# Local attention in a stack of transformer layers: one matmul over 160 keys for each pair of heads, or four blocks of 32 queries and 64 keys

## The diff under test

Scores are made for each window of 32 queries and its 64 keys, so a group of two heads has four matmuls with 32 columns of weights each, written to 32 partitions of PSUM; all 16 heads of a tile fill two banks of 512 columns. The masks of a whole bank go in first, by one matmul. A tile has two maximum operations, sixteen exponentials (one for each head, 64 columns, its negated maximum as bias, its sum by accum_out), eight transposes as two units (PT0, PT1), and thirty-two weighing matmuls, which run after the loop's next tile has begun. V0 and V1 are projected for 64 positions at a time into two halves of the partitions, and SyncE copies windows between the halves in eight transfers a tile. Units go round four banks. The rotary table is loaded for each layer and multiplied in place.

```diff
-        v_tile = sb("v_tile", [P, 2, H, DH + 1])
-        v_last = sb("v_last", [P, 2, GROUPS, 2, DH + 1])
-        neg_max = sb("neg_max", [P, 2, 2])
-        probs, probs_t = sb("probs", [P, 2, 2 * KEYS]), sb("probs_t", [P, 2, 3, P])
-        inv_sum = sb("inv_sum", [P, 2, 2])
-        outs, outs_t = sb("outs", [P, 2, S]), sb("outs_t", [P, 8, P])
+        values = sb("values", [P, 2, 4, 2, GROUPS, DH])
+        neg_max, sums, inverse = sb("neg_max", [P, H]), sb("sums", [P, H]), sb("inverse", [P, H])
+        probs, probs_t = sb("probs", [P, S]), sb("probs_t", [P, GROUPS, P])
+        outs, outs_t = sb("outs", [P, S]), sb("outs_t", [P, 8, P])
...
-        Q0, Q1, QT0, QT1, V0, O0, V1, KT0, O1, K0, KT1, K1, W = range(13)
-        UNITS = 13
+        V0, V1, O0, O1, Q0, PT0, QT0, Q1, PT1, W, QT1, K0, KT0, K1, KT1 = range(15)
+        UNITS = 15
+        RING = 4
         FIRST = [Q0, Q1, K0, K1, V0, V1, Q0, Q1, QT0, QT1, K0, K1, KT0, KT1]
         FIRST_TILE = [0, 0, 0, 0, 0, 0, 1, 1, 0, 0, 1, 1, 0, 0]
         LAST = [O0, O1, W]
-        ACT_UNITS = [Q0, QT0, Q1, QT1, V0, O0, V1, KT0, O1, KT1, K0, K1]
-        DVE_UNITS = [Q0, Q1, K0, K1, W]
+        ACT_UNITS = [V0, V1, O0, O1, PT0, Q0, QT0, PT1, Q1, QT1, K0, KT0, K1, KT1]
+        DVE_UNITS = [Q0, Q1, W, K0, K1]
...
-            return 5 + (u + p) % 3
+                return 4 + (u if i == "first" else LAST.index(u)) % RING
+            return 4 + (u + 3 * p) % RING
...
+            def stage_values(to):
+                for h in range(2):
+                    low, high = slice(h * DH, h * DH + WIN), slice(h * DH + WIN, (h + 1) * DH)
+                    sp.dma_start(values[low, to, 0, h, :, :], values[high, 1 - to, 3, h, :, :]).then_inc(values_staged, 16)
+                    sp.dma_start(values[high, to, 0, h, :, :], values[low, to, 1, h, :, :]).then_inc(values_staged, 16)
+                    sp.dma_start(values[low, to, 2, h, :, :], values[high, to, 1, h, :, :]).then_inc(values_staged, 16)
+                    sp.dma_start(values[high, to, 2, h, :, :], values[low, to, 3, h, :, :]).then_inc(values_staged, 16)
...
+                if u in (V0, V1):
+                    m = (V0, V1).index(u)
+                    for h in range(2):
+                        mm = pe.matmul(psum[h * DH:(h + 1) * DH, bank, :], x_tile[:, x_of, m * DH:(m + 1) * DH], qkv_w[:, (4 + h) * CH:(5 + h) * CH],
+                                       start=True, stop=True)
+                    mm.then_inc(unit, 1)
...
-            def make_scores(g, p, index, t):
-                pe.wait_ge(out_left, CREDIT + index * GROUPS + g + (-2 if g >= 3 else (-1, -1, -4)[g]))
-                pe.matmul(score(g), q_t[:, p, g, :], k_t[:, p, g, :], start=True, stop=False)
-                pe.matmul(score(g), ident16[:], mask[:, bass.ds(t, 1), :], start=False, stop=True).then_inc(scored, 1)
-            def turn_probs(g, index):
-                pe.wait_ge(exped, index * GROUPS + g + 1)
-                if g >= 2:
-                    pe.wait_ge(turned_left, index * GROUPS + g - 1)
-                for h in range(2):
-                    pe.transpose(turn_bank(g)[:, h * P:(h + 1) * P], probs[:, g % 2, OWN[h]:OWN[h] + P], consts["ident"])
-                pe.transpose(turn_bank(g)[:, 2 * P:3 * P], probs[:, g % 2, OLD[0]:OLD[0] + P], consts["ident"]).then_inc(turned, 1)
-            def weigh(g, p, index):
-                pe.wait_ge(turned_left, index * GROUPS + g + 1)
-                pe.matmul(weighed(g), probs_t[:, g % 2, 2, :], v_last[:, p, g, :, :], start=True, stop=False)
-                for h in range(2):
-                    mm = pe.matmul(weighed(g)[:, h, :], probs_t[:, g % 2, h, :], v_tile[:, p, 2 * g + h, :], start=False, stop=(h == 1))
-                mm.then_inc(summed, 1)
+                    if isinstance(i, str):
+                        pe.wait_ge(out_left, CREDIT + 2 * (l + 1) * WEIGHED)
+                    else:
+                        pe.wait_ge(out_left, CREDIT + 2 * (l * WEIGHED + i) + half + 1)
+                    turn_unit(outs[:, half * CH:(half + 1) * CH], bank_of(u, p, i))
+            def put_masks(index, t):
+                pe.wait_ge(exped, CREDIT + 2 * index)
+                for half in range(2):
+                    pe.matmul(score(half), ident16[:], mask[:, bass.ds(t, 1), :].to_broadcast([P, 8, 2 * WIN]), start=True, stop=False)
+            def make_scores(half, p):
+                for g in range(half * HALF, (half + 1) * HALF):
+                    at = (g % HALF) * P
+                    for w in range(4):
+                        keys = k_t[:, p, g, :].rearrange("p (h k) -> p h k", k=KEYS)[:, :, WIN * w:WIN * w + DH]
+                        mm = pe.matmul(score(half)[windows[w], at:at + P], q_t[:, p, g, windows[w]], keys, start=False, stop=(g % HALF == HALF - 1))
+                mm.then_inc(scored, 1)
+            def turn_probs(u, index, bank):
+                half = (PT0, PT1).index(u)
+                pe.wait_ge(exped, CREDIT + 2 * index + half + 1)
+                turn_unit(probs[:, half * CH:(half + 1) * CH], bank)
+            def weigh(p, number):
+                pe.wait_ge(out_left, CREDIT + 2 * number)
+                for half in range(2):
+                    for g in range(half * HALF, (half + 1) * HALF):
+                        at = (g % HALF) * P
+                        for w in range(4):
+                            mm = pe.matmul(weighed_bank(half)[windows[w], at:at + P], probs_t[:, g, windows[w]], values[:, p, w, :, g, :],
+                                           start=True, stop=True)
+                    mm.then_inc(weighed, 1)
...
+                            put_masks(index, t)
+                            pe.wait_ge(act_took, before("act", l, i) - (len(ACT_UNITS) - 1 - ACT_UNITS.index(PT1)))
+                            pe.wait_ge(values_staged, 128 * (l * WEIGHED + i + 1))
+                            weigh(1 - p, l * WEIGHED + i)
                             pe.wait_ge(act_took, before("act", l, i))
-                            pe.wait_ge(last_staged, 64 * (index + 1))
-                            make_scores(0, p, index, t)
-                            pe.wait_ge(tile_staged[p], 32 * (l * (18, 17)[p] + 4 * b + j + 2))
-                            do(Q0)
-                            units = {0: [Q1], 1: [QT0, QT1], 2: [V0, O0], 3: [V1, KT0], 4: [O1, K0], 5: [KT1], 6: [K1], 7: [W]}
-                            for g in range(GROUPS):
-                                if g + 1 < GROUPS:
-                                    make_scores(g + 1, p, index, t)
-                                if g:
-                                    weigh(g - 1, p, index)
-                                turn_probs(g, index)
-                                for u in units.get(g, ()):
-                                    do(u)
-                            weigh(GROUPS - 1, p, index)
+                            pe.wait_ge(keys_staged, 32 * (index + 1))
+                            for half in range(2):
+                                make_scores(half, p)
+                            for u in range(UNITS):
+                                if u == Q0:
+                                    pe.wait_ge(tile_staged[p], 32 * (l * (18, 17)[p] + 4 * b + j + 2))
+                                do(u)
...
-                    m = (V0, V1).index(u)
-                    dst, func = v_tile[:, to, 8 * m:8 * m + 8, 0:DH], ACT.Copy
-                    src = src.rearrange("p (h d) -> p h d", d=DH)
+                    window = 2 * (V0, V1).index(u) + 1
+                    act.activation(values[0:DH, to, window, 0, :, :], by_head(src)[0:DH], ACT.Copy)
+                    dst, src, func = values[DH:P, to, window, 1, :, :], by_head(src)[DH:P], ACT.Copy
...
-            def exp(g, p, index):
-                act.wait_ge(maxed, index * GROUPS + g + 1)
-                if g >= 2:
-                    act.wait_ge(turned, index * GROUPS + g - 1)
-                for h in range(2):
-                    e = act.activation(probs[:, g % 2, h * KEYS:(h + 1) * KEYS], score(g)[:, h * KEYS:(h + 1) * KEYS], ACT.Exp,
-                                       bias=neg_max[:, g % 2, h:h + 1])
+            def exp(half, index):
+                act.wait_ge(maxed, 2 * index + half + 1)
+                act.wait_ge(inverted, 1 + index)
+                for h in range(8 * half, 8 * half + 8):
+                    e = act.activation(probs[:, h * DH:(h + 1) * DH], score(half)[:, (h % 8) * DH:(h % 8 + 1) * DH], ACT.Exp,
+                                       bias=neg_max[:, h:h + 1], accum_out=sums[:, h:h + 1])
                 e.then_inc(exped, 1)
-            def take_turned(g, index):
-                act.wait_ge(turned, index * GROUPS + g + 1)
-                if g >= 2:
-                    act.wait_ge(summed, index * GROUPS + g - 1)
-                act.activation(probs_t[:, g % 2, :, :], turn_bank(g).rearrange("p (k q) -> p k q", q=P), ACT.Copy).then_inc(turned_left, 1)
...
```

(121 more changed lines are left out.)

63 lines of the change are left out of this document (22 added, 41 removed).

## What the kernel has to compute

```python
DIM, DEPTH, HEADS, DIM_HEAD, WINDOW, INNER, QK_SCALE = 128, 6, 16, 64, 32, 1024, 8.0
qkv = shift_tokens(x) @ Wqkv                 # 128 -> 3 * 1024
q, k, v = 16 heads of 64
q = l2norm(q) * qs;  k = l2norm(k) * ksc
q = q * cos * scale + rotate_half(q) * sin * scale
k = k * cos / scale + rotate_half(k) * sin / scale
# blocks of w = 32 queries see their own 32 keys and the 32 before them
mask = (it < jb) | (it > jb + w) | (jb == -1)
sim = einsum('bhwie,bhwje->bhwij', bq, bk2) * QK_SCALE      # 32 x 64 for each block
attn = softmax(where(mask, -max, sim), -1)
out = einsum('bhwij,bhwje->bhwie', attn, bv2)
x = out @ Wo + x
```

## Baseline

| | |
|---|---|
| time, median of 3 | 8925.39 us (8912.02 to 8926.89) |
| the profiled execution's own time | 8923.4 us |
| its span in the profile | 8920.9 us |
| granted TensorE clock, mean | 0.969 of full |
| busy: PE, PEld | 8403.3 us (94%), 5264.1 us (59%) |
| busy: DVE, ACT, POOL | 5553.5 us (62%), 4842.0 us (54%), 3359.8 us (38%) |

### Profiler output for the unedited kernel

The page is one execution under the profiler, slowest core; times in us unless marked ns, Lnnn a source line. Parts: engine busy times, 40 slices in busy tenths (PEclk is TensorE's granted clock), DMA queues, the critical chain, the costliest instruction groups (busy, mean ns, idle before and its releaser), DMA issues. The chain is left out here.

```text
span 8920.9 us, 159927 instructions
## 1 busy us (share of the span) xinstructions
PE 8403.3 (94%) x46946; PEld 5264.1 (59%) x46946; DVE 5553.5 (62%) x13477; ACT 4842.0 (54%) x10551; POOL 3359.8 (38%) x1620
## 2 busy tenths in 40 slices
PE   8999999998999998899999999999999999999999
PEld 4444444444444443577667766776677567757775
DVE  5666666663345554666566656665666566656665
ACT  4444444552324443566556656665666466646664
POOL 1111111010001111566455646663666366636663
PEclk9999999998989999899999999999999999999999
DMA  0000000000000000100100010001000100010001
GB/s 28 3 1 3 1 3 1 1 1 20 0 7 1 1 1 10 26 13 15 31 13 15 13 31 15 13 15 33 12 15 14 33 12 14 14 33 13 13 15 37
DMA packets 364053, 120.51 MB, mean 14 GB/s; under 512 B 321096, under 2 KB 350320, under 8 KB 362368
## 3 DMA queue, kind: packets, MB, share of 16 engines
q1 hardware_dynamic: 363776, 117.12, 5.6%
HBM read 32.36 MB, written 2.10 MB: 4 GB/s over the span
## 5 line engine op out<-in xcount | busy, mean ns | idle before, releaser
L1587 POOL TENSOR_TENSOR D_roped<-D_by_cos,D_by_sin 128x1024 f32<-128x1024 f32 x408 | 963.0, 2360 | 1791.4 <-DVE D_by_sin L1863 1791.4
L1801 ACT ACTIVATE D_probs<-D_psum,D_neg_max 128x160 f32<-128x160 f32 x3072 | 1042.5, 391 | 1049.1 <-DVE D_neg_max L1881 1039.7
L1881 DVE TENSOR_REDUCE D_neg_max<-D_psum 128x2 f32<-128x320 f32 x1536 | 753.0, 490 | 1074.3 <-PE D_psum L1647 1037.3
L1621 PE MATMUL D_psum<-D_qkv_w,D_x_tile 128*128 128x512 f32 x2424 | 1279.5, 612 | 96.1 <-ACT D_square L1794 53.8
L1589 POOL TENSOR_TENSOR D_rnorm<-D_norm_c,const_minus_half 128x16 f32<-128x16 f32 x408 | 1188.0, 2912 | 50.4
L1646 PE MATMUL D_psum<-D_k_t,D_q_t 128*128 128x320 f32 x3072 | 1112.9, 444 | 24.6 <-ACT D_k_t L1794 24.6
L1661 PE MATMUL D_psum<-D_v_tile,D_probs_t 128*128 128x65 f32 x6144 | 853.8, 262 | 0.0
L1661 PEld LDWEIGHTS D_psum<-D_v_tile,D_probs_t 128*128 128x128 f32 x6144 | 808.2, 192 | 0.0
L1593 POOL TENSOR_TENSOR D_roped<-D_roped,D_rnorm 128x1024 f32<-128x1024 f32 x408 | 776.6, 1904 | 58.4
L488 DVE TENSOR_REDUCE A_att_part_max<-A_psum 128x1 f32<-128x512 f32 x1024 | 660.8, 686 | 193.8 <-PE A_psum L372 193.3
L1794 ACT ACTIVATE D_square<-D_psum 128x512 f32<-128x512 f32 x816 | 487.7, 598 | 506.4 <-DVE D_by_sin L1863 492.3
(11 more groups left out here) (259 smaller groups left out, 15976.8 us busy)
## 6 DMA issues: line engine op xcount, KB each, us to landing
D_v_last<-D_v_tile SPq DMA_DIRECT2D x386, 65.0 KB, 2.2
D_k_t<-D_k_t SPq DMA_DIRECT2D x386, 64.0 KB, 2.3
D_x_chunk<-D_xb SPq DMA_DIRECT2D x120, 128.0 KB, 2.3
D_x_tile<-D_xa SPq DMA_DIRECT2D x420, 32.0 KB, 1.8
D_qkv_w<-local_qkv SPq DMA_DIRECT2D x7, 1536.0 KB, 6.7
B_w<-gated_w SPq DMA_DIRECT2D x2, 2048.0 KB, 10.6
D_out_w<-local_out SPq DMA_DIRECT2D x7, 512.0 KB, 7.3
D_up_w<-local_up SPq DMA_DIRECT2D x6, 384.0 KB, 3.1
```

The source lines that it names most:

```text
L1587: pool.tensor_tensor(roped[:, which, :], by_cos[:, which, :], by_sin[:, which, :], ALU.add).then_inc(cos_sin_added, 1)
L1621: pe.matmul(psum[:, bank, :], x_tile[:, x_of, :], qkv_w[:, n * CH:(n + 1) * CH], start=True, stop=True).then_inc(unit, 1)
L1801: e = act.activation(probs[:, g % 2, h * KEYS:(h + 1) * KEYS], score(g)[:, h * KEYS:(h + 1) * KEYS], ACT.Exp, bias=neg_max[:, g % 2, h:h + 1])
L1881: dve.tensor_reduce(neg_max[:, g % 2, :], score(g).rearrange("p (h k) -> p h k", k=KEYS), AX.X, ALU.max, negate=True).then_inc(maxed, 1)
```

## A guess before measuring

The prediction took TensorE to set the pace: 3.9 us less work a tile, 3.2 given back in a new wait, so 0.7 us a tile, 130 us in all over 192 tiles, giving 8795 us, range 8380 to 9280.

## Timing with the edit

Slower: a run takes 0.88% more time than it did.

| | before | after |
|---|---|---|
| time, median of 4 | 8923.08 us (8912.02 to 8926.89) | 9000.77 us (8994.69 to 9002.73) |
| ratio, 95% interval | | 1.0088 (1.007 to 1.0105) |
| span of the profiled execution | 8920.9 us | 8992.8 us |
| granted TensorE clock, mean | 0.969 | 0.897 |
| PE busy | 8403.3 us (94%) | 7473.9 us (83%) |

The kernel became 0.9% slower, 78 us, while every engine lost busy time. The slices of the profile's page show where: from the eighteenth on (stage D) PE fell from nines to sevens and eights, and so did its granted clock. First the two rows of the page before, then the same two of the page after.

The account below looks back on a forecast made before the run.

Parts of the forecast that it names:

- TensorE saving 3.9 us: Attention stage, each tile: 13.0 us of TensorE work for eight groups becomes 9.1 us with small matmuls, masks and turns.
- TensorE sets the pace before: In the stage that changes, TensorE's matmuls follow one another without waits; the page has it 94% busy.
- Neighbours on different columns overlap, by two at least, 0.12 us each: Score and weighing matmuls on 32-column tiles overlap by two at least: 7.7 us a tile, against 15.6 in series.
- TensorE waits about 3.2 us: Before turning probabilities, TensorE waits for ScalarE's sixteen exponentials and value copies, 10.6 us from scores' start: about 3.2 us.
- the 7.6 us put: TensorE's own work before the probabilities can be turned: scores, V0, V1, O0, O1 and Q0, 7.6 us a tile.
- less work than the tile lasts: VectorE and GpSimd were each taken to have less work than a tile lasts; no time was added for them.
- The way to the other side: Small matmuls overlap too little, some 0.2 us each, adding 5.1 us a tile: about 9,770 us; slower had chance 0.38.

## Afterwards

### Why the prediction was wrong

The forecast was 8795 us, 1.5% faster, with TensorE saving 3.9 us in each of the 192 tiles of 128 queries and a new wait giving back 3.2. Measured was 9000.77 us against 8923.08, ratio 1.0088 (1.007 to 1.0105). The range (8380 to 9280) held it, the direction was wrong.

**The main cause.** Two things made up for all that TensorE saved, new waits and the slower clock behind them. First, a tile became one loop through ScalarE, TensorE and VectorE, with nothing of another tile's scores or exponentials beside it: sixteen exponentials and the value copies take 7.1 us on ScalarE (7607.32 to 7614.43 in the trace), then TensorE turns the probabilities and makes the projections up to that of the keys, then VectorE norms the keys, takes the weighed values and finds the maxima, and only then the next exponentials start. TensorE waits 5.65 us of the tile's 23.90. Second, after these waits the granted clock was 0.50 (1.2 GHz) for over 6 us in each tile, which costs 2.3 us. With four useless matmuls put into the waits of each tile the clock stayed at 1.00 and the kernel took 8560.43 us, 440 us less, and 4% faster than before the change. So the half clock alone turned a gain into a loss, and the waits took most of the rest. With one exponential of 512 columns for each half of the heads in place of eight (maxima and sums of the heads left out) it took 7884.37 us (one execution), 5.81 us a tile less, of which 3.5 are the shorter exponentials and 2.3 the clock.

**"TensorE sets the pace before": right.** It had 98.17 us busy of 100 at 7600 to 7700 us, at a clock of 1.00.

**"Neighbours on different columns overlap, by two at least, 0.12 us each": the mechanism right, the size off.** Thirty-two score matmuls take 1.89 us, 0.06 each, against 0.24 for a full one of 128 columns. With weights on four column tiles of 32 that is 4.1 times as fast (7.7 us in series by the 0.24, 1.89 measured). The Trainium skill (TensorE: Matmul & The Clock Gate, Part 3: Packing small matmuls) reports 2.38 times for three column tiles and 512 moving columns. The trace agrees that such matmuls overlap; its factor is for another shape. The attention matmuls fell from 13.0 to about 5.1 us a tile, so TensorE saves 7.9 us and not 3.9. The step erred on the slow side.

**"TensorE waits about 3.2 us": this step failed, by its size and by what it left out.** The time from the start of the scores to the first turning of probabilities came out as forecast, 10.6 us and 10.46 measured (7604.10 to 7614.56), but in part by luck: the exponentials took 4.7 us and not 5.6, and the first of them started 3.2 us after the scores and not 2.6, as VectorE had other work ahead of the maxima. TensorE was through with its own work in that time earlier than the 7.6 us put (about 6), since the small matmuls were faster than assumed: 4.5 us of waits there, so part of the larger saving went straight into waiting. (By the forecast's own terms the wait was 10.6 less 7.6, 3.0 us and not 3.2, which would have given about 8,750 us.) Another 1.17 us stood ahead of the scores. And the forecast dismissed VectorE as it has less work than the tile lasts, while its order closes the loop. With VectorE taking the maxima ahead of the weighed values the kernel took 8704.21 us, 297 us less; with only the scores freed 1.2 us earlier it took 8997.08, no change.

**The half clock: missing from the forecast.** It priced all TensorE work at full clock while forecasting waits of 3.2 us a tile. It is the largest single term that was left out: 440 us, by the kernel with the four useless matmuls.

**The way to the other side** was given as matmuls that overlap too little, with about 9,770 us. They overlapped better than assumed. The kernel got slower all the same, through the waits and the clock; so the chance of 0.38 for slower rested on a mechanism that did not act.

The sum by what was measured, per tile: 23.4 before, less 7.9 of matmuls, plus 5.65 of waits, plus 2.3 of clock is 23.45; the trace has 23.90. The other 0.45 us was not traced to a cause.

### What to carry to other kernels

A restructuring that makes the pacing engine cheaper can also serialize the stages: write down the loop of one tile over all engines, in each engine's own order, and add it up before the busy times. If TensorE will then wait for long twice a tile, as here for 1.96 and 2.52 us, price the work behind the waits at the half clock as well: it was 440 us here. Where the trace charges a wait to a line, ask what stands behind it: the 1.17 us ahead of the scores were not on the path (freeing them left the time at 8997.08 us), while VectorE's order behind them was.

### What the runs showed of the hardware that was not expected

- Two waits of 1.96 and 2.52 us, with one projection between them, were enough for the granted clock to fall to 0.50, for over 6 us; four float32 matmuls of 512 columns in them (about 3.5 us of work) kept it at 1.00. With the exponentials shortened, waits of 1.17, 0.19 and 0.74 us a tile left it at 1.00 too.
- An exponential of 64 columns starts every 0.20 us without its sum (eight in 1.59 us), and every 0.29 us with it (eight in 2.33 us): the read of the accumulator is a record of its own, and 16 of them make 1.48 us of the path.
- A VectorE operation of 16 columns, the clamp of the norms, took 1.77 us (7603.64 to 7605.41), while the same line takes 0.17 us at 7621.01. GpSimd's multiplication at L1600 ran from 7603.49 to 7605.40, and both ended together. Over the changed kernel's whole trace the line ran 408 times: the 222 that took over 0.3 us each ended within 0.04 us of a GpSimd operation's end, and none of the 186 shorter ones overlapped one. By the Trainium skill (SBUF — State Buffer, Who interferes with whom) VectorE and GpSimd share a port pair as an exclusive lock, held for a whole instruction, which a tensor_scalar like this one takes in its two-port modes. The trace agrees with that, but no run took the GpSimd operation away. The 1.6 us lie in the loop ahead of the maxima; what they cost there was not measured (an estimate from these durations is at most 1.6 us in each of 192 tiles, some 300 us).
